# When the tail of a side stage is mixed into the main loop's next step, and the normalisation behind it moves

## The chip, the cores and the metric

The kernel runs on the 8 cores of one Trainium2 chip, each with its own share of the batch; nothing passes between cores. The metric is the device time of one execution, taken on the slowest core, in microseconds (us). Profiles show core 6, the slowest of the profiled execution. The engines are TensorE (PE in the rows; PEld is its loading of weights), VectorE (DVE), ScalarE (ACT), GpSimd (POOL) and SyncE (SP).

## The reference

Six residual sub-layers run one behind the other on x of 16 x 512 x 128. Two of them matter here.

```
x = x + 0.5 * L0_ffn(layernorm(x))        # eight experts, gated ("moe")
x = x + L0_attn(layernorm(x))             # causal attention with a latent ("latent")
x = x + 0.5 * L0_ffn(layernorm(x))        # moe
x = x + 0.5 * L1_ffn(layernorm(x))        # 32 prototypes, the nearest two weighted ("proto")
x = x + L1_attn(layernorm(x))             # causal attention over windows of 16 tokens, 2 windows back, and the first token ("local")
x = x + 0.5 * L1_ffn(layernorm(x))        # proto
```

For each token, `L1_ffn` takes the distances to 32 prototypes, keeps the nearest two with weights w, and sums `A[p] (B[p] x)` over these two, each of rank 16. `L1_attn` takes softmax attention of each query over its window's keys and multiplies by mixed output weights. The kernel takes two such windows at a time: 32 queries, with 64 keys and the first token.

## The kernel before

A core holds two sequences (b = 0 and 1) of 512 x 128 in `x_res`. Each sub-layer is worked out for b = 0 and b = 1 in turn, and the two sequences are staggered: while one goes through a main stage, the other goes through a stage beside it.

**The main loop.** `Local` is the window attention. It runs 16 steps (both sequences, 8 each) and a tail; a step handles a pair of windows, units 2s and 2s + 1. Every step has 16 slots, and each engine runs a program that walks over steps and slots by itself. The tables in the class (`PE_SCORE`, `DVE_MAX`, `ACT_EXP`, `DVE_INVERT`, `POOL_NORMALISE`, `PE_TURN`, ...) say in which slot an engine issues which part. For a pair of windows the parts are: scores on TensorE (L2369 and L2377), row maxima on VectorE (L2122), exponents on ScalarE (L2262), reciprocals of the row sums on VectorE (L2127), the scaling on GpSimd (L2075), and a step later the transposes on TensorE (L2390), their copy `local_pT` (L2048, on ScalarE for an even pair, on VectorE for an odd one), the products with the windows (`attend`, L2408 and L2410) and their copies (L2059). After every second pair TensorE projects 128 tokens out (`project_out`, L2425 and L2427).

**Work beside it.** `Side` holds a list of ticks of another stage. After each slot an engine advances its list in proportion to the slots gone by, of `SIDE[0]` = 86 in all, and `finish()` issues all that is left at once. Beside the first sequence's steps stand the last expert stage and then the prototype stage, both for b = 1: 65 + 64 = 129 ticks over 9 slots of a prologue and the steps from 0 on. Slot 12 of step 4 is the 86th, so there the list is empty by itself. In the kernel before, `side_steps` calls `finish()` at the head of step 4 instead, when the prototype stage stands at its 44th tick. Left are the second to fourth `down` (L640, TensorE), their weighting (L506, VectorE), four `turn` (L652, TensorE) with their copies (L618, ScalarE), the bias product (L688), four `up` (L658), and the addition to x (L512, VectorE).

**The second normalisation.** Sequence b = 1 can enter the window attention once the prototype stage has added to its x. `NORM_STATS` is where VectorE waits for that and takes mean and variance (L133 to L158), `NORM_RSTD` where GpSimd raises the variance to the power -1/2 (L171), `NORM_APPLY` where VectorE scales (L182), `NORM_TURN` where TensorE transposes (L191), `NORM_COPY` where ScalarE copies the result out (L196) and GpSimd adds the output bias to x (L2080), and `NORM_KEYS` where VectorE takes differences for the windows (L2112). The projections of b = 1 (L2344, L2348) start in step 6.

**Order and waiting.** Each engine runs its instructions strictly as they are issued; semaphores pass results between engines. The order on TensorE's list of tasks (`self.jobs`) also sets which of four banks a task gets.

Of the kernel before, what the change touches and what calls it, by code (L numbers as in the profile page):

```python
# [52 lines left out]
class Signal:  # L53


    def __init__(self, nc, name, per=1):
        self.sem, self.per = nc.alloc_semaphore(name), per
# [1840 lines left out]
class Local:  # L1898
# [28 lines left out]
    def __init__(self, nc, m):  # L1927
        self.nc, self.m = nc, m
        s = lambda name, per=1: Signal(nc, "local_" + name, per)
        self.scores, self.mx, self.exp, self.inv = s("scores"), s("row_maxima"), s("probabilities"), s("row_sums_inverted")  # L1930
        self.normed, self.turned, self.z = s("probabilities_normed"), s("probabilities_transposed"), s("z")
        self.back = {True: s("pT_copied_dve"), False: s("pT_copied_act")}
        self.z_sb = {True: s("z_copied_dve"), False: s("z_copied_act")}
        self.projected = {True: s("projections_copied_dve"), False: s("projections_copied_act")}
        self.proj, self.keys, self.first = s("projections", self.NPJ), s("windows_copied", 2), s("first_token_copied")
        self.o, self.added, self.biased, self.cleared = s("attended", NT), s("x_added", NT), s("bias_added"), s("margins_cleared")
        self.summed = s("M1_summed")

        step = self.NORM_STEP
        self.NORM_STATS, self.NORM_RSTD, self.NORM_APPLY = (step, 0), (step, 4), (step, 10)  # L1940
        self.NORM_TURN, self.NORM_COPY, self.NORM_KEYS = (step + 1, 0), (step + 1, 1), (step + 1, 2)
        self.FIRST_PROJECT = (0, step + 2)

        self.jobs = [("norm", 0, 0)] + [("proj", 0, n) for n in range(NC + 1)]
        for step in range(self.STEPS):
            for slot in range(self.SLOTS):
                if slot == self.PE_TURN:
                    self.jobs += self.pairs("turn", step - 1)
                if slot == self.PE_ATTEND:
                    self.jobs += self.attends(step - 1)  # L1950
                if slot == self.PE_OUT:
                    self.jobs += self.outs(step - 2)
                if (step, slot) == self.NORM_TURN:
                    self.jobs.append(("norm", 1, 0))
                self.jobs += self.projections(self.PE_PROJECT, step, slot)
# [103 lines left out]
        return copy(self.zT[:, :, 1 + w * QW:1 + (w + 1) * QW], self.bank(("attend", u, 0)).rearrange("p (h q) -> p h q", q=QW))  # L2059

    def side_steps(self, side, s):
        if s == self.NORM_STATS[0]:
            side.finish()
        if s == self.AFTER:
            side.start(self.m.after_local, self.SIDE[1])

# [37 lines left out]
    def vector(self, dve, side):  # L2104
        nc, m, norm = self.nc, self.m, self.norm

        def windows(b):

            dve.wait_ge(norm.out.sem, norm.out.at(b))
            xnT, kwin = self.xnT[:, b], self.kwin[:, b]  # L2110
            for i in (1, 0):
                nc.vector.tensor_scalar(kwin[:, :, i * QW:(i + 1) * QW], xnT[:, i * QW:i * QW + L].rearrange("p (w k) -> p w k", k=QW),  # L2112
                                               xnT[:, QW - 1:QW], None, ALU.subtract).then_inc(self.keys.sem, 1)

        def project(b, n):
            dve.wait_ge(self.proj.sem, self.proj.at(b, n + 1))
            self.copy_projection(nc.vector.tensor_copy, b, n).then_inc(self.projected[True].sem, 1)

        def maximum(u):
            if u < self.UNITS:  # L2120
                dve.wait_ge(self.scores.sem, self.scores.at(u))
                nc.vector.tensor_reduce(self.nmax[:, u % 4, :], self.scored(u), AX.X, ALU.max, negate=True).then_inc(self.mx.sem, 1)  # L2122

        def invert(u):
            if u < self.UNITS:
                dve.wait_ge(self.exp.sem, self.exp.at(u))
                nc.vector.reciprocal(self.rinv[:, u % 4, :], self.rsum[:, u % 4, :]).then_inc(self.inv.sem, 1)  # L2127

        def copy_back(v):
            if 0 <= v < self.PAIRS and self.by_dve(("turn", v, 0)):  # L2130
                self.wait_for_back(dve, v)
                self.copy_back(nc.vector.tensor_copy, v).then_inc(self.back[True].sem, 1)

        def copy_z(u):
            if 0 <= u < self.UNITS and self.by_dve(("attend", u, 0)):
                self.wait_for_z(dve, u)
                self.copy_z(nc.vector.tensor_copy, u).then_inc(self.z_sb[True].sem, 1)

        def add(outs):
            for job in outs:  # L2140
                _, b, k = job
                dve.wait_ge(self.o.sem, self.o.at(b, k + 1))
                if k == 0:
                    dve.wait_ge(self.biased.sem, self.biased.at(b))
                xk = m.x[:, b * NT + k, :]
                nc.vector.tensor_tensor(xk, xk, self.bank(job)[:, 0:D], ALU.add).then_inc(self.added.sem, 1)
                if b == NB - 1 and 0 < k < NT - 1:

                    dve.wait_ge(self.added.sem, self.added.at(b, k))
                    end.partial(k - 1)  # L2150
# [22 lines left out]
        for s in range(self.STEPS):  # L2173
            self.side_steps(side, s)
            for slot in range(self.SLOTS):
                for i in range(2):
                    if slot == self.DVE_MAX[i]:
                        maximum(2 * s + i)
                for i in range(2):
                    if slot == self.DVE_INVERT[i]:  # L2180
                        invert(2 * s + i)
                if slot == self.DVE_BACK:
                    copy_back(s - 1)
                for i in range(2):
                    if slot == self.DVE_Z[i]:
                        copy_z(2 * (s - 1) + i)
                if slot == self.DVE_ADD:
                    add(self.outs(s - 2))
                if (s, slot) in self.END_STATS:
                    p = self.END_STATS.index((s, slot))  # L2190
                    dve.wait_ge(self.added.sem, self.added.at(NB - 1, NT - 1 + p))
                    end.partial(NT - 2 + p)
                    if p == 0:
                        end.clear()
                    end.sums(p)
                    end.mean_var(p)
                if (s, slot) in self.END_APPLY:
                    end.apply(self.END_APPLY.index((s, slot)))
                if (s, slot) == self.END_NEAR:
                    end.nearness(0)  # L2200
                    end.members(0)
                    end.rank(0)
                    end.make_key(0)
                    end.largest_key(0)
                    end.pair(0)
                if (s, slot) == self.END_WEIGHTS[0]:
                    end.distance_gap(0)
                if (s, slot) == self.END_WEIGHTS[1]:
                    end.weights(0)
                if (s, slot) == self.NORM_STATS:  # L2210
                    dve.wait_ge(m.proto.done.sem, m.proto.done.at(1))
                    norm.vector_stats(dve, 1, 1)
                if (s, slot) == self.NORM_APPLY:
                    norm.vector_apply(dve, 1, 1)
                if (s, slot) == self.NORM_KEYS:
                    windows(1)
                for _, b, n in self.projections(self.DVE_PROJECT, s, slot):
                    if n % 2:
                        project(b, n)
                side.tick()  # L2220
# [454 lines left out]
```

## Time and profile before

| | us |
|---|---|
| median of the three runs shown | 443.88 |
| the three runs | 431.04, 443.88, 447.24 |
| profiled execution, its own time | 435.87 |
| its span on core 6, first to last instruction | 434.3 |
| spans of its eight cores | 427.8 to 434.3 |
| TensorE busy | 375.3 |
| VectorE, ScalarE, GpSimd busy | 225.6, 244.6, 161.0 |

The profiled execution's own time is 1.6 us over its span. The timeline's columns are: start in us, duration in us, engine, line of the kernel, operation, output<-input, shape and count of instructions merged in the row, and in brackets the idle time of the engine ahead of it with what ended it. A row that merges many instructions gives the time from the first one's start to the last one's end; neighbours on TensorE overlap at the edges, so distances are best taken from start to start.

### The profile page before, as it was taken

The numbers are of one execution on the slowest core, as the hardware profiler recorded it, in microseconds if no ns is written. First come the engines' busy times: TensorE is split into PE (matmuls) and PEld (weight loads), VectorE is DVE, ScalarE is ACT, GpSimd is POOL, SyncE is SP. The second block draws the span as 40 slices with busy tenths as digits, with TensorE's granted clock in tenths as the row PEclk, the third lists the DMA queues.
The fourth block names the chain that finished last, engine by engine and source line by source line (L and its number), as shares of the span: only waits on it lengthen the run. The fifth ranks groups of instructions, "written<-read, shape, count | busy, mean of one in ns | idle before, by whom it ended". The sixth has DMA issues, their size and how long they took to land. (4 is left out here: it accounts for less than half of the span.)

```text
span 434.3 us, 11333 instructions; the slowest of 8 cores (427.8 to 434.3 us)
## 1 busy us (share of the span) xinstructions
PE 375.3 (86%) x3612; PEld 279.0 (64%) x3612; DVE 225.6 (52%) x703; ACT 244.6 (56%) x880; POOL 161.0 (37%) x226
## 2 busy tenths in 40 slices
PE   5997899889879988999687497969879999989887
PEld 4485666578556766756564375548468878877566
DVE  2545375654753675556773575465243344355454
ACT  1435678868767777577731125645235655766322
POOL 5540157865444576168550200443021211332110
PEclk9866579999999997799899869986988999999999
DMA  6840312121642541210000000000000000000001
GB/s 175 162 149 24 78 46 57 44 74 27 156 135 51 191 115 39 66 32 3 0 2 2 0 0 2 3 2 2 0 2 2 4 2 2 5 2 2 3 19 31
DMA packets 21321, 18.54 MB, mean 43 GB/s; under 512 B 7824, under 2 KB 16336, under 8 KB 21008
## 3 DMA queue, kind: packets, MB, share of 16 engines
q1 hardware_dynamic: 18384, 13.63, 12.5%
q10 hardware_dynamic: 2880, 4.19, 3.4%
q8 instruction: 31, 0.51, 0.5%
q14 instruction: 26, 0.21, 0.2%
HBM read 7.32 MB, written 2.62 MB: 23 GB/s over the span
## 5 line engine op out<-in xcount | busy, mean ns | idle before, releaser
L1737 POOL TENSOR_TENSOR latent_p<-latent_p,latent_rinv 128x512 f32<-128x512 f32 (+1 forms) x96 | 83.6, 899 | 82.7 <-DVE latent_rinv L1598 82.7
L1679 ACT ACTIVATE latent_p<-bank,latent_nmax 128x128 f32<-128x128 f32 (+3 forms) x128 | 67.4, 539 | 16.4 <-DVE latent_nmax L1593 15.9
L1593 DVE TENSOR_REDUCE latent_nmax<-bank 128x1 f32<-128x384 f32 (+3 forms) x88 | 54.5, 636 | 23.3 <-PE bank L1826 23.1
L1824 PE MATMUL bank<-latent_stack,q_stack 128*128 128x128 f32 (+3 forms) x128 | 53.3, 468 | 12.9 <-ACT latent_p L1679 10.2
L2075 POOL TENSOR_TENSOR local_p<-local_p,local_rinv 128x256 f32<-128x256 f32 x32 | 19.8, 619 | 85.0 <-DVE local_rinv L2127 84.2
L1836 PE MATMUL bank<-ident,latent_p 128*128 128x128 f32 x320 | 46.3, 289 | 4.9 <-POOL latent_p L1737 3.0
L2262 ACT ACTIVATE local_p<-bank,local_nmax 128x65 f32<-128x65 f32 x128 | 38.6, 325 | 11.9 <-DVE local_nmax L2122 11.9
L1687 ACT COPY latent_pT<-bank 128x512 f32<-128x512 f32 x56 | 32.4, 592 | 21.6 <-PE bank L1836 21.0
L1836 PEld LDWEIGHTS bank<-ident,latent_p 128*128 128x128 f32 x320 | 37.7, 150 | 7.8 <-issue 7.5
L1824 PEld LDWEIGHTS bank<-latent_stack,q_stack 128*128 128x128 f32 x128 | 27.2, 215 | 22.9 <-issue 22.6
L402 PE MATMUL bank<-expert_w,moe_xnT 128*128 128x512 f32 x64 | 34.7, 648 | 2.0 <-ACT moe_wT L360 1.1
L2427 PE MATMUL bank<-M,local_zT 128*128 128x128 f32 x256 | 30.3, 277 | 0.0
L1826 PE MATMUL bank<-causal,identb 128*128 128x128 bf16 x128 | 30.3, 244 | 0.0
L2427 PEld LDWEIGHTS bank<-M,local_zT 128*128 128x128 f32 x256 | 29.8, 195 | 0.0
L2059 ACT COPY local_zT<-bank 128x512 f32<-128x512 f32 x32 | 17.4, 600 | 21.4 <-PE bank L2410 21.2
L2262 ACT ACTIVATION_READ_ACCUMULATOR local_p<-bank,local_nmax 128x1 f32 x128 | 27.7, 216 | 0.0
L268 DVE SCALAR_TENSOR_TENSOR x_res<-bank,moe_w,x_res 128x128 f32<-128x128 f32 x64 | 21.3, 347 | 12.0 <-PE bank L402 8.1
L1679 ACT ACTIVATION_READ_ACCUMULATOR latent_p<-bank,latent_nmax 128x1 f32 x128 | 27.4, 214 | 0.0
L1851 PE MATMUL bank<-latent_pT,lat 128*32 128x128 f32 x640 | 24.5, 281 | 1.6 <-ACT latent_pT L1687 0.7
L2410 PE MATMUL bank<-local_pT,xwin 64*128 64x512 f32 (+1 forms) x64 | 20.4, 554 | 3.8 <-DVE local_pT L2048 3.8
L1826 PEld LDWEIGHTS bank<-causal,identb 128*128 128x128 bf16 x128 | 13.2, 103 | 16.2 <-issue 11.8
L1851 PEld LDWEIGHTS bank<-latent_pT,lat 128*32 128x32 f32 x640 | 16.0, 110 | 10.6 <-issue 9.8
(288 smaller groups left out, 747.1 us busy)
## 6 DMA issues: line engine op xcount, KB each, us to landing
q_stack<-q_high SPq DMA_DIRECT2D x56, 64.0 KB, 2.0
q_stack<-q_low SPq DMA_DIRECT2D x56, 64.0 KB, 2.0
Wqk<-in_L_attn_w_qkv SPq DMA_DIRECT2D x2, 512.0 KB
products_per_g<-fold_buf ACTq DMA_DIRECT2D x1, 1024.0 KB, 6.4
rows_per_h<-products_per_g ACTq DMA_DIRECT2D x1, 1024.0 KB, 7.0
products_per_h<-fold_buf ACTq DMA_DIRECT2D x1, 1024.0 KB, 4.6
x_res<-in_L_attn_x_bld SPq DMA_DIRECT2D x2, 256.0 KB, 3.9
expert_w<-in_L_ffn_expert_w SPq DMA_DIRECT2D x1, 512.0 KB, 7.7
```

Of the source, the lines that this page charges most:

```text
L268: nc.vector.scalar_tensor_tensor(xk, self.low_bank(use, k)[:, e * D:(e + 1) * D], w[:, k, e:e + 1], xk, ALU.mult, ALU.add).then_inc(mix.se ...
L402: nc.tensor.matmul(self.high_bank(use, k) if half else self.low_bank(use, k), self.xnT[:, k * P:(k + 1) * P], m.expert_w[:, half * L:(half ...
L1593: nc.vector.tensor_reduce(self.nmax[:, u % 2, j0:j1], self.scored(u, beat), AX.X, ALU.max, negate=True).then_inc(self.mx.sem, 1)
L1679: nc.scalar.activation(self.p[:, u % self.PBUFS, j, 0:n], self.scored(u, beat)[:, j - j0, :], ACT.Exp, bias=self.nmax[:, u % 2, j:j + 1], ...
L1687: nc.scalar.copy(self.pT[:, u % 2, k, :], self.bank(job)).then_inc(self.back[False].sem, 1)
L1737: last = nc.gpsimd.tensor_tensor(pu, pu, bc(self.rinv[:, u % 4, j:j + 2], 2, end - start), ALU.mult)
L1824: nc.tensor.matmul(bank[:, j - j0, :], self.qS[:, (b * NG + g) % 2, j, qb * P:(qb + 1) * P], self.latS[:, b, 0:(qb + 1) * P], start=True, ...
L1826: last = nc.tensor.matmul(bank[:, j - j0, qb * P:(qb + 1) * P], m.identb[:, :], m.causal[:, :], start=False, stop=True, skip_group_check=True)
L1836: last = nc.tensor.transpose(bank[:, j * P:(j + 1) * P], self.p[:, u % self.PBUFS, j, k * P:(k + 1) * P], m.ident[:, :])
L1851: last = nc.tensor.matmul(bank[j * LD:(j + 1) * LD, 0:P], self.lat[:, b, k, :], self.pT[:, u % 2, k, j * P:(j + 1) * P], start=(k == 0), s ...
L2262: last = nc.scalar.activation(self.p[:, v % self.PBUFS, g, u % 2 * KW:(u % 2 + 1) * KW], self.scored(u)[:, g, :], ACT.Exp, bias=self.nmax[ ...
L2427: last = nc.tensor.matmul(bank[:, 0:D], self.zT[:, h, k * P:(k + 1) * P], m.M1[:, h, :], start=False, stop=(h == H - 1))
```

## The change

Two things change in `Local`, and nothing else. First, no engine flushes the side list at the head of step 4; the ticks run on by slots, and VectorE calls `finish()` only where it takes the statistics. Second, the six points of the second normalisation get new places: statistics in step 4 slot 13 instead of 0, the power in slot 14 instead of 4, the scaling in step 5 slot 2 instead of step 4 slot 10, and transposes, copy and window differences in slots 3, 4 and 5 of step 5 instead of 0, 1 and 2.

```diff
@@ Local.__init__
         step = self.NORM_STEP
-        self.NORM_STATS, self.NORM_RSTD, self.NORM_APPLY = (step, 0), (step, 4), (step, 10)
-        self.NORM_TURN, self.NORM_COPY, self.NORM_KEYS = (step + 1, 0), (step + 1, 1), (step + 1, 2)
+        self.NORM_STATS, self.NORM_RSTD, self.NORM_APPLY = (step, 13), (step, 14), (step + 1, 2)
+        self.NORM_TURN, self.NORM_COPY, self.NORM_KEYS = (step + 1, 3), (step + 1, 4), (step + 1, 5)
@@ Local.side_steps
     def side_steps(self, side, s):
-        if s == self.NORM_STATS[0]:
-            side.finish()
         if s == self.AFTER:
             side.start(self.m.after_local, self.SIDE[1])
@@ Local.vector
                 if (s, slot) == self.NORM_STATS:
+                    side.finish()
                     dve.wait_ge(m.proto.done.sem, m.proto.done.at(1))
                     norm.vector_stats(dve, 1, 1)
```

Two lines fewer stand ahead of the functions, so the same instruction has a slightly smaller line number in the changed kernel. The tables below give each engine's instructions in their order, from TensorE's transposed weights (L676) on. Before, on TensorE:

```order
L676 MATMUL bank<-ident,proto_w 128x128
L640 MATMUL bank<-BT,proto_xnT 128x512
L652 MATMUL bank<-ident,proto_hw 128x128 x4
...
L688 MATMUL bank<-proto_b,proto_wT 128x512
L658 MATMUL bank<-AT,proto_hwT 128x128 x4
L652 MATMUL bank<-ident,proto_hw 128x128 x4
L658 MATMUL bank<-AT,proto_hwT 128x128 x12
L2369 MATMUL bank<-window,identb 128x260 x2
L2377 MATMUL bank<-local_qk 32x64 x32
L2390 MATMUL bank<-ident,local_p 128x128 x4
L2410 MATMUL bank<-local_pT,xwin 128x512
```

And in the changed kernel:

```order
L676 MATMUL bank<-ident,proto_w 128x128
L2368 MATMUL bank<-window,identb 128x260 x2
L2376 MATMUL bank<-local_qk 32x64 x32
L2389 MATMUL bank<-ident,local_p 128x128 x4
L640 MATMUL bank<-BT,proto_xnT 128x512
...
L652 MATMUL bank<-ident,proto_hw 128x128 x4
L658 MATMUL bank<-AT,proto_hwT 128x128 x4
L2409 MATMUL bank<-local_pT,xwin 128x512
L2407 MATMUL bank<-local_pT,xwin 128x8x32
L2409 MATMUL bank<-local_pT,xwin 128x8x32
L658 MATMUL bank<-AT,proto_hwT 128x128 x8
```

Scores and transposes of step 4 now stand ahead of the last three `down`, and its `attend` between the second and the third `up`.

On VectorE, from step 3's addition to x on, before:

```order
L2146 TENSOR_TENSOR x_res<-x_res,bank 128x128
L506 TENSOR_TENSOR proto_hw<-bank,proto_w 128x512 x3
L512 TENSOR_TENSOR x_res<-x_res,bank 128x512
L133 BN_STATS local_bn<-x_res 128x6 x4
...
L158 SCALAR_TENSOR_TENSOR local_var_eps<-local_sums 128x4
L2122 TENSOR_REDUCE local_nmax<-bank 128x4
L2048 COPY local_pT<-bank 128x512
L2122 TENSOR_REDUCE local_nmax<-bank 128x4
L182 TENSOR_SCALAR local_xn<-x_res,local_mean,local_rstd 128x128 x4
L2127 RECIPROCAL local_rinv<-local_rsum 128x4 x2
```

And in the changed kernel:

```order
L2048 COPY local_pT<-bank 128x512
L506 TENSOR_TENSOR proto_hw<-bank,proto_w 128x512
L2120 TENSOR_REDUCE local_nmax<-bank 128x4
L512 TENSOR_TENSOR x_res<-x_res,bank 128x512
L2125 RECIPROCAL local_rinv<-local_rsum 128x4
L133 BN_STATS local_bn<-x_res 128x6 x4
...
L158 SCALAR_TENSOR_TENSOR local_var_eps<-local_sums 128x4
L2125 RECIPROCAL local_rinv<-local_rsum 128x4
L182 TENSOR_SCALAR local_xn<-x_res,local_mean,local_rstd 128x128 x4
```

Maxima and the copy `local_pT` moved ahead of the addition; both reciprocals of the step are now behind it, the second also behind the statistics.

On ScalarE, from the copy of the transposed weights on, in the changed kernel (before, the four L618 stood together ahead of all eight exponents):

```order
L614 COPY proto_wT<-bank 128x128
L618 COPY proto_hwT<-bank 128x4x128
L2261 ACTIVATE local_p,local_rsum<-bank,local_nmax 128x65 x4
L618 COPY proto_hwT<-bank 128x4x128
L2261 ACTIVATE local_p,local_rsum<-bank,local_nmax 128x65 x4
L618 COPY proto_hwT<-bank 128x4x128 x2
L2059 COPY local_zT<-bank 128x16x32 x2
```

The third and the fourth copy now stand behind the exponents of the step's second unit.

## Rows read from the trace of the kernel before

**Rows 1.** The page: the span, and part 1, busy time, share and instructions per engine.

```profile
span 434.3 us, 11333 instructions; the slowest of 8 cores (427.8 to 434.3 us)
...
PE 375.3 (86%) x3612; PEld 279.0 (64%) x3612; DVE 225.6 (52%) x703; ACT 244.6 (56%) x880; POOL 161.0 (37%) x226
```

**Rows 2.** Timeline of TensorE, core 6: start, duration, instruction, idle ahead and releaser.

```profile
270.99 1.10 PE L402 MATMUL bank<-expert_w,moe_xnT 128*128 128x512 f32 x2 [1.14 <-ACT moe_wT L360]
...
291.74 1.09 PE L191 MATMUL bank<-ident,proto_xn 128*128 128x128 f32 x4 [3.81 <-DVE proto_xn L182]
...
306.65 1.02 PE L640 MATMUL bank<-BT,proto_xnT 128*128 128x512 f32 x2
308.02 0.63 PE L652 MATMUL bank<-ident,proto_hw 128*128 128x128 f32 x4 [0.35 <-ACT proto_wT L614]
308.62 1.10 PE L640 MATMUL bank<-BT,proto_xnT 128*128 128x512 f32 x2
...
310.73 1.10 PE L640 MATMUL bank<-BT,proto_xnT 128*128 128x512 f32 x2 [0.58 <-DVE proto_hw L506]
...
312.84 1.10 PE L688 MATMUL bank<-proto_b,proto_wT 128*128 128x512 f32 x2 [0.58 <-DVE proto_hw L506]
...
314.67 0.60 PE L652 MATMUL bank<-ident,proto_hw 128*128 128x128 f32 x4
...
317.78 0.39 PE L2369 MATMUL bank<-window,identb 128*128 128x260 bf16 x2
...
318.89 0.66 PE L2390 MATMUL bank<-ident,local_p 128*128 128x128 f32 x4
321.85 1.19 PE L2410 MATMUL bank<-local_pT,xwin 64*128 64x512 f32 x1 [2.31 <-DVE local_pT L2048]
...
332.81 0.40 PE L2369 MATMUL bank<-window,identb 128*128 128x260 bf16 x2
```

**Rows 3.** The same view in a later step: projection, two attends, the next score.

```profile
360.37 0.38 PE L2425 MATMUL bank<-local_M_sum,local_x_const 128*128 128x128 f32 x2
...
364.26 0.69 PE L2410 MATMUL bank<-local_pT,xwin 64*128 64x512 f32 x1
...
365.32 0.40 PE L2369 MATMUL bank<-window,identb 128*128 128x260 bf16 x2
```

**Rows 4.** Timeline of VectorE, core 6, from the stage's addition on.

```profile
318.05 0.69 DVE L512 TENSOR_TENSOR x_res<-x_res,bank 128x512 f32<-128x512 f32 x1 [5.36 <-PE bank L658]
...
320.58 0.16 DVE L158 SCALAR_TENSOR_TENSOR local_var_eps<-local_sums 128x4 f32<-128x4 f32 x1
...
322.07 1.12 DVE L182 TENSOR_SCALAR local_xn<-x_res,local_mean,local_rstd 128x128 f32<-128x128 f32 x4
323.10 0.17 DVE L2127 RECIPROCAL local_rinv<-local_rsum 128x4 f32<-128x4 f32 x1
```

**Rows 5.** Timeline of ScalarE, core 6: the stage's last copy, step 4's exponents.

```profile
315.36 0.58 ACT L618 COPY proto_hwT<-bank 128x512 f32<-128x512 f32 x1 [2.42 <-PE bank L652]
321.20 0.32 ACT L2262 ACTIVATE local_p<-bank,local_nmax 128x65 f32<-128x65 f32 x1 [5.26 <-DVE local_nmax L2122]
...
322.38 0.33 ACT L2262 ACTIVATE local_p<-bank,local_nmax 128x65 f32<-128x65 f32 x1
```

**Rows 6.** Timeline of GpSimd, core 6: the power, then step 4's scalings.

```profile
320.88 1.01 POOL L171 TENSOR_TENSOR local_rstd<-local_var_eps,neg_half 128x4 f32<-128x4 f32 x1 [13.76 <-DVE local_var_eps L158]
323.42 1.31 POOL L2075 TENSOR_TENSOR local_p<-local_p,local_rinv 128x256 f32<-128x256 f32 x2 [1.52 <-DVE local_rinv L2127]
```

**Rows 7.** Windows of core 6: busy time (instructions) per engine, granted clock, DMA.

```profile
290.00:300.00 10.00, 7.91 (x91) 6.14 (x92) 4.74 (x24) 4.61 (x22) 2.20 (x3) 0.54 0.00 0
306.50:317.80 11.30, 9.80 (x60) 6.83 (x59) 2.12 (x4) 3.58 (x7) 0.61 (x1) 1.00 0.01 1
321.80:327.80 6.00, 5.95 (x82) 4.56 (x83) 1.91 (x8) 3.81 (x19) 2.56 (x4) 0.50 0.01 3
332.80:365.30 32.50, 32.31 (x438) 27.15 (x436) 11.24 (x29) 19.36 (x82) 4.94 (x8) 1.00 0.01 2
```

## The prediction

> **What bounds the kernel now.** I read the page first: the span is 434.3 us on core 6, TensorE is busy for 86% of it, no other engine reaches 60% [rows 1]. So TensorE is where a microsecond must appear or vanish. Next I read TensorE's timeline around the edit. Times below are from the span's start on core 6.
>
> Before the change, local step 3 ends with `attend`, and then the rest of the prototype stage is issued in one go: from the second `down` (L640) at 306.65 to step 4's first score matmul (L2369) at 317.78 [rows 2]. That is a chain over three engines: `down` on TensorE, the weighting on VectorE (L506), the next `down`. Its period is 2.11 us (308.62 to 310.73, and 310.73 to 312.84), of which TensorE idles 0.58, twice, and 0.35 once ahead at L652: 1.51 us in all. Then step 4 is short, but its `attend` (L2410) waits 2.31 us for `local_pT`, because VectorE has the stage's addition, the statistics and a maximum ahead of that copy [rows 2, 4]. After that gap the same instructions take about twice as long: that first L2410 1.19 us, where at 364.26 it takes 0.69 [rows 3]; the windows show a granted clock of 0.50, that is 1.2 GHz, from 321.8 to 327.8 and 1.00 (2.4 GHz) in the 11.3 us from 306.5 [rows 7]. Step 6 begins at 332.81.
>
> So the stretch 306.65 to 332.81 is 26.16 us. TensorE idles 1.51 + 2.31 = 3.82. The work that ran at the lower level, a step's two attends, a score, the normalisation's four transposes and four of `local_p` took 5.9 us; at the upper level it is 1.06 (364.26 to 365.32 in [rows 3]) + 1.11 (317.78 to 318.89 in [rows 2]) + 2 x 0.44 = 3.05. So the clock costs 2.9. Work at full speed is 26.16 - 3.82 - 2.9 = 19.4 us, and no order of these instructions can do better than a gain of 6.7 us, 1.5%.
>
> **The change part by part.** No arithmetic is added or removed. What moves is how step 4 mixes with the tail of the stage, and where the second normalisation stands.
>
> *1. Step 4 on TensorE.* Score and the transposes of `local_p` now start at 306.65; the stage's rest follows, with `attend` inside it. I lay it out with the durations of [rows 2]: score 1.11, transposes 0.5, so the second `down` starts at 308.26. It takes 1.02, VectorE's weighting about 0.8 with both hand-overs (a period of 2.04 to 2.11, as before), so the four weightings are done and the bias product (L688) starts at 314.3. Idle in this part: three times 0.67, where turns and a wait alternate. Bias and first `up` take 1.83 (312.84 to 314.67, where L652 is next), to 316.14. The fourth `turn` now needs a copy (L618) that ScalarE issues behind the exponents of unit 9; these need a maximum that VectorE takes only behind the fourth weighting: 314.17, + 0.35 for the maximum, + 1.18 for the exponents (321.20 to 322.38), + 0.58 for the copy [rows 5], + hand-overs = 316.5. TensorE waits 0.43. Then `turn` 0.43, `up` 0.9, attends 1.07, two `up` 1.8: 320.8, result at 320.9. Idle in all: 3 x 0.67 + 0.43 = 2.4, against 1.5 before. The 2.31 ahead of `attend` goes: the copy `local_pT` is ready at 312.7.
>
> *2. What is queued behind VectorE's addition.* The addition (L512) now stands ahead of both reciprocals (L2127) of step 4, and the statistics ahead of the second. It can't begin before 321.04. From the addition to the last of the statistics is 2.53 us (318.05 to 320.58) [rows 4]; with the one reciprocal in between the second starts at 323.73. GpSimd scales `local_p` 0.32 later and takes 0.61 (323.10 on VectorE, then 323.42 and twice 0.6) [rows 4, 6], so the transposes of step 5 (L2390) can start at 324.80. TensorE's score of step 5 ends at 321.88: **a new wait of 2.9 us**.
>
> *3. The normalisation.* GpSimd's power (L171) is now behind that scaling: 324.66 to 325.67 (1.01 us in [rows 6]). VectorE applies it from 325.85 and ends 1.12 later [rows 4], and TensorE's transposes (L191) start at 327.11. Between them and step 5's own TensorE idles **another 1.4 us** after slow transposes (0.87).
>
> *4. Step 5's rest.* L191 0.43, `project_out` 3.89 (360.37 to 364.26), attends 1.06 [rows 3]: step 6 at 332.49 if the clock is at its upper level. ScalarE's transposed copy and the window differences end by 330 us, ahead of the first projection, so they cost nothing; if TensorE came 2.5 us earlier they would be the next wait.
>
> *5. The clock.* Nearest rows: after an idle of 2.31 us it was at the lower level for some 5.8 us; after 3.81 us at 291.74 for some 8 us [rows 2, 7]; after 1.14 us at 270.99 not at all: L402 took 1.10 us for 512 columns, no more than L640 at 310.73 [rows 2]. With 2.9 us of idle I take the lower level from 324.8 on for 5.8 us, to 330.6. What runs before 327.11 is hidden in the wait, so 3.5 us count and cost half: 1.75. The bounds are 0 (it doesn't fall) and 2.9 (8 us). Sum: 332.49 + 1.75 = 334.24, that is **1.4 us later than before**; with the bounds -0.3 to +2.6. The Trainium skill (TensorE: Matmul & The Clock Gate, Why this matters for your kernels) advises "No PE-idle gaps >~3µs between matmul bursts" to keep the clock up. The 2.31 us gap here was under that and the clock fell, so the trace does not follow it. By that rule the new 2.9 us gap would also cost no clock, and the kernel would be 0.3 us faster instead of 1.4 slower.
>
> *6. After step 6.* From 332.8 to 365.3 TensorE is busy at clock 1.00 almost throughout [rows 7], so a shift at step 6 is carried to the end.
>
> **Time.** The profiled execution took 435.87 us (span 434.3 and 1.6 around it): 435.87 + 1.4 = 437.3. The three runs shown are 431.04, 443.88 and 447.24, so it lies below their median, 443.88. I take the middle of these four executions, 439.9, plus 1.4: **441.3 us**.
>
> **Rivals.**
> - *Waits exchanged for waits, lower clock once* (forecast): +0.4 to +2.6. Chance 0.58. For it: the queue behind the addition is plain in the order, and all durations are from the trace.
> - *The clock stays up in step 5*: for it, no row between a harmless 1.14 us and the 2.31 us tells where the cost begins, against it, 2.9 is beyond both. -0.3, or 435.6 against the profiled 435.87. It decides if the row of L2390 in step 5 shows 0.6 us. Chance 0.20. The Trainium skill's sentence quoted above (TensorE: Matmul & The Clock Gate, Why this matters for your kernels) is this rival.
> - *The shift is absorbed later* by short waits after 365 us: 0, 435.9. Chance 0.07. Against it: hardly any idle until there.
> - *The new waits don't appear* (addition and reciprocals earlier than I lay out): down to the floor, -6.7, 429.2. Chance 0.05. It decides if VectorE's addition ends before 318.5, which needs the last `up` before `attend`; the order puts it behind.
> - *Slower: the clock falls inside step 4.* The stage's chain is now stretched from 10 to 14 us with 2.4 us of idle in four pieces. Once at the lower level, some 10 us of work between 308 and 321 would take up to twice as long: +7 to +10, 443 to 446. It decides if a gap in there reaches clearly more than the 1.14 us that did no harm; my largest is 0.67. Chance 0.10.
>
> A measurement of this kernel can tell about 2%, 8.8 us. Only the last reaches it, with the spread between runs added on both sides: faster 0.05, same 0.85, slower 0.10. The range takes the spread of the runs shown (431 to 447) shifted by -0.3 to +2.6 and leaves out the ends: 432 to 449.
>
> **What would show it.** In the profile after: L2390 of step 5 with 2.9 us of idle ahead of it, put down to GpSimd's `local_p`; L191 with about 1.4 behind VectorE's `local_xn`; no wait over 0.5 at L2410 in step 4; a wait of 0.4 at the fourth L652 for ScalarE; window 306 to 321 at clock 1.00; step 6's score 27.6 us after step 4's. If the step 5 waits are under 1 us, part 2 is wrong; if the clock is 0.5 before 320, the last rival holds.

## The result, and the profile after

The changed kernel took 438.63 us (median of four runs, 435.47 to 439.01). Against the kernel before the ratio is 1.0104, with a 95% interval of 1.0064 to 1.0144: **1% slower**, small but clear of noise. A second measurement, in the first experiment, gave 1.008 (1.0045 to 1.0115). Ratios, and the mean spans below, leave out executions in which one die ran at a lower clock throughout.

The page of the changed kernel shows almost nothing: a span 3 us longer, the same instructions and busy times.

```profile
span 437.5 us, 11333 instructions; the slowest of 8 cores (429.8 to 437.5 us)
...
PE 373.5 (85%) x3612; PEld 278.7 (64%) x3612; DVE 225.4 (52%) x703; ACT 244.2 (56%) x880; POOL 161.0 (37%) x226
```

TensorE's timeline on core 4, now the slowest, tells where the time is. It answers to [rows 2]; line numbers are one or two lower, as said with the change.

```profile
307.15 0.39 PE L2368 MATMUL bank<-window,identb 128*128 128x260 bf16 x2
...
308.75 1.02 PE L640 MATMUL bank<-BT,proto_xnT 128*128 128x512 f32 x2
...
310.72 1.10 PE L640 MATMUL bank<-BT,proto_xnT 128*128 128x512 f32 x2 [0.51 <-DVE proto_hw L506]
...
314.94 1.10 PE L688 MATMUL bank<-proto_b,proto_wT 128*128 128x512 f32 x2 [0.58 <-DVE proto_hw L506]
...
317.14 0.63 PE L652 MATMUL bank<-ident,proto_hw 128*128 128x128 f32 x4 [0.21 <-ACT proto_hwT L618]
...
318.59 0.69 PE L2409 MATMUL bank<-local_pT,xwin 64*128 64x512 f32 x1
...
321.54 0.39 PE L2368 MATMUL bank<-window,identb 128*128 128x260 bf16 x2
...
325.52 0.63 PE L2389 MATMUL bank<-ident,local_p 128*128 128x128 f32 x4 [2.81 <-POOL local_p L2073]
327.78 1.09 PE L191 MATMUL bank<-ident,local_xn 128*128 128x128 f32 x4 [1.63 <-DVE local_xn L182]
...
329.09 5.81 PE L2426 MATMUL bank<-M,local_zT 128*128 128x128 f32 x32
...
335.90 0.40 PE L2368 MATMUL bank<-window,identb 128*128 128x260 bf16 x2
```

The wait ahead of `attend` is gone (L2409 has no bracket). In its place stand 2.81 us ahead of step 5's transposes of `local_p` and 1.63 ahead of the normalisation's. Behind them the projection's matmuls took 5.81 us, against 3.74 at the upper clock level. Cores 1, 4 and 6 look like this. On the other five the level had already fallen when the 2.81 us ended: the transposes of `local_p` took 1.08 instead of 0.63 us, and the next wait is so much shorter. Core 0:

```profile
322.08 1.08 PE L2389 MATMUL bank<-ident,local_p 128*128 128x128 f32 x4 [2.81 <-POOL local_p L2073]
324.34 1.09 PE L191 MATMUL bank<-ident,local_xn 128*128 128x128 f32 x4 [1.17 <-DVE local_xn L182]
```

Back on core 4, VectorE and GpSimd show the queue that makes the waits:

```profile
321.81 0.69 DVE L512 TENSOR_TENSOR x_res<-x_res,bank 128x512 f32<-128x512 f32 x1 [6.68 <-PE bank L658]
322.42 0.17 DVE L2125 RECIPROCAL local_rinv<-local_rsum 128x4 f32<-128x4 f32 x1
...
324.34 0.16 DVE L158 SCALAR_TENSOR_TENSOR local_var_eps<-local_sums 128x4 f32<-128x4 f32 x1
324.44 0.18 DVE L2125 RECIPROCAL local_rinv<-local_rsum 128x4 f32<-128x4 f32 x1
```

```profile
324.76 0.61 POOL L2073 TENSOR_TENSOR local_p<-local_p,local_rinv 128x256 f32<-128x256 f32 x1 [1.42 <-DVE local_rinv L2125]
325.34 1.01 POOL L171 TENSOR_TENSOR local_rstd<-local_var_eps,neg_half 128x4 f32<-128x4 f32 x1
```

VectorE stood idle for 6.68 us at the addition, with a reciprocal behind it whose input was ready. The windows of core 4 (columns as in [rows 7]) show the upper level all through step 4. They show a mean of 0.57 from step 5's transposes to 333.5, and in it 0.50 from 326.7 to 333.4:

```profile
307.10:321.50 14.40, 12.53 (x133) 8.85 (x134) 3.34 (x6) 7.15 (x25) 0.53 (x1) 1.00 0.01 2
325.50:333.50 8.00, 6.35 (x31) 6.16 (x32) 3.03 (x10) 3.84 (x20) 2.86 (x4) 0.57 0.01 2
326.70:333.40 6.70, 5.62 (x27) 5.65 (x28) 2.85 (x10) 3.84 (x20) 1.91 (x3) 0.50 0.01 2
335.90:368.40 32.50, 32.31 (x438) 27.14 (x436) 11.24 (x29) 19.36 (x82) 4.93 (x8) 1.00 0.01 2
```

A single core misleads here, since each catches the lower level in another place. So from here on I give means over the eight cores of a profile, from each step's first score matmul to the next one's, in us:

| kernel | step 3 | step 4 | step 5 | 3 to 6 | 6 to the last | ratio to before (95%) |
|---|---|---|---|---|---|---|
| before | 21.18 | 5.96 | 8.55 | 35.69 | 62.13 | 1 |
| the change | 10.05 | 14.39 | 13.97 | 38.40 | 62.13 | 1.0104 (1.0064, 1.0144) |
| the change again | 10.13 | 14.39 | 14.01 | 38.54 | 62.13 | 1.0080 (1.0045, 1.0115) |
| reciprocals first | 10.33 | 14.39 | 12.74 | 37.45 | 62.92 | 1.0074 (1.0043, 1.0105) |
| dummies in step 5 | 9.94 | 14.39 | 11.67 | 35.99 | 62.28 | 1.0041 (1.0008, 1.0075) |
| flush kept, late places | 21.21 | 4.21 | 10.21 | 35.63 | 62.80 | 1.0047 (1.0015, 1.0079) |
| later places | 10.29 | 14.39 | 11.48 | 36.17 | 62.41 | 1.0033 (1.0007, 1.0060) |
| both | 10.32 | 14.39 | 7.05 | 31.76 | 62.18 | 0.9929 (0.9898, 0.9960) |
| before, dummies | 21.39 | 5.23 | 7.70 | 34.32 | 62.16 | 0.9971 (0.9940, 1.0001) |
| both, dummies in step 2 | 10.33 | 14.39 | 7.05 | 31.77 | 62.73 | 0.9935 (0.9903, 0.9966) |
| both, flush kept | 20.83 | 4.22 | 7.70 | 32.76 | 62.19 | 0.9971 (0.9912, 1.0031) |
| both, dummies in steps 2 and 3 | 8.82 | 14.39 | 7.05 | 30.25 | 62.22 | 0.9850 (0.9764, 0.9937) |

Steps count from 0, and the last column but one ends at the last step's score. The times of a row come from one profiled execution. Step 3 lasts 9.94 to 10.33 us in the six mixed rows in which nothing up to it differs, so differences of the stretch carry up to 0.4 us that are not the edit's. Where the clock doesn't fall, a step repeats far better: step 4 to 0.03 us over the cores and kernels.

### The profile page after: what moved, and what is told of

The parts are those of the page before. It is cut to its first block and busy times, and to the rows that moved or that the text cites. A ratio compares the mean times of both kernels' runs of the same rounds, so it can differ in the third digit from the quotient of the medians.

```text
span 437.5 us, 11333 instructions; the slowest of 8 cores (429.8 to 437.5 us)
## 1 busy us (share of the span) xinstructions
PE 373.5 (85%) x3612; PEld 278.7 (64%) x3612; DVE 225.4 (52%) x703; ACT 244.2 (56%) x880; POOL 161.0 (37%) x226
## 5 line engine op out<-in xcount | busy, mean ns | idle before, releaser
L1836 PE MATMUL bank<-ident,latent_p 128*128 128x128 f32 x320 | 45.4, 285 | 4.9 <-POOL latent_p L1737 3.0
L2426 PE MATMUL bank<-M,local_zT 128*128 128x128 f32 x256 | 33.2, 293 | 0.0
L2426 PEld LDWEIGHTS bank<-M,local_zT 128*128 128x128 f32 x256 | 32.7, 211 | 0.0
L2343 PE MATMUL bank<-local_xnT,Wqk 128*128 128x256 f32 x64 | 21.0, 411 | 0.8 <-ACT local_xnT L196 0.8
```

What stands on the lines that cost most here:

```text
L1836: last = nc.tensor.transpose(bank[:, j * P:(j + 1) * P], self.p[:, u % self.PBUFS, j, k * P:(k + 1) * P], m.ident[:, :])
L2343: nc.tensor.matmul(bank[:, 0:self.HALF], m.Wqk1[:, 0, c, :], self.xnT[:, b, tokens], start=True, stop=True)
L2426: last = nc.tensor.matmul(bank[:, 0:D], self.zT[:, h, k * P:(k + 1) * P], m.M1[:, h, :], start=False, stop=(h == H - 1))
```

## The experiments

### The changed kernel again

> The changed kernel once more, to size the difference. In the two profiles the stretch from step 3's first score matmul to step 6's is 35.4 to 35.9 us before (mean of eight cores 35.7) and 37.5 to 39.5 after (38.4): +2.7 us, which is a ratio of 1.006. Theory 'exchange of waits': all of the difference arises there, so the ratio is 1.004 to 1.009. Theory 'something else besides' (the work after step 6, or the spread between cores, adds to it): 1.010 or more, as the first measurement's 1.0104 has it.

1.008, as the exchange of waits has it (1.004 to 1.009), though the interval, 1.0045 to 1.0115, does not shut out 1.010. The stretch is 2.85 us longer than before, the work from step 6 on the same to 0.01 us. The mean span over the cores rose by 3.3 us in this measurement (429.6 to 432.9). So the stretch carries most of it; some 0.5 us I can't place.

### Reciprocals ahead of the addition

```diff
-                    if slot == self.DVE_INVERT[i]:
+                    if slot == (12 if s == self.NORM_STEP else self.DVE_INVERT[i]):
                         invert(2 * s + i)
```

> The changed kernel with both reciprocals of step 4 in slot 12, ahead of the stage's addition. Theory 'queue behind the addition': the wait of 2.8 us at step 5's transposes of local_p disappears, but the wait ahead of the normalisation's transposes grows from 1.6 to about 4.0 us, since these hang on the addition anyway: step 6 comes 0.7 us sooner, stretch 37.7, ratio to before 1.003 to 1.007. Rival 'the two waits add up': removing one removes 2.8 us, stretch 35.6, ratio 1.000. Rival 'clock': one idle of 4 us leaves a longer time at the lower level than two short ones, stretch 38.5 to 39, no gain over the changed kernel.

TensorE's timeline on core 5 shows that the first wait is gone and the second has grown.

```profile
321.72 0.66 PE L2389 MATMUL bank<-ident,local_p 128*128 128x128 f32 x4
...
326.16 1.09 PE L191 MATMUL bank<-ident,local_xn 128*128 128x128 f32 x4 [3.79 <-DVE local_xn L182]
```

L191 comes 5.54 us after the step's first score matmul (320.62) instead of 6.24 (321.54 to 327.78): 0.70 sooner, as laid out. The stretch fell by 0.95. Two waits hang on one addition; they don't add up. The rival that the longer idle costs more clock inside the step fell: step 5 is 1.2 us shorter. But the ratio hardly moved, and the table shows one reason: from step 6 on the kernel lost 0.79 us. On five of eight cores one late step takes 9.4 to 9.5 us instead of 8.2, with the same 1.42 us wait ahead of it, and then a lower level:

```profile
383.77 0.38 PE L2368 MATMUL bank<-window,identb 128*128 128x260 bf16 x1 [1.42 <-ACT local_p L2261]
384.07 1.19 PE L2376 MATMUL bank<-local_qk 64*32 64x64 f32 x64
```

In the changed kernel the same place, behind the same wait, ran at the upper level:

```profile
386.71 0.27 PE L2368 MATMUL bank<-window,identb 128*128 128x260 bf16 x1 [1.43 <-ACT local_p L2261]
386.92 0.86 PE L2376 MATMUL bank<-local_qk 64*32 64x64 f32 x64
```

The ratio, 1.0074, is a little over what was expected, by that loss. So part of a gain can be given back 50 us later. From step 6 on the program is the same, and three cores of this very run kept the upper level behind the same wait. What decides it, the moment at which the wait falls or the idle time long before it, these runs don't show.

### Dummy matmuls in step 5's waits

```diff
-    WARM = (0, 0)
+    WARM = (0, 7)
...
                 bank = take(job)
+                if v == self.NORM_STEP:
+                    keep_warm(nc, m, bank, 12)
                 pe.wait_ge(self.normed.sem, self.normed.at(2 * v + 1))
```

> The changed kernel with dummy matmuls in the two waits of step 5: 12 ahead of the transposes of local_p and 7 ahead of the normalisation's, some 2.6 and 1.5 us of work at the upper level. Waits stay as long; only the clock changes. Theory 'clock carries half': step 5 lasts 11.6 to 12.0 us instead of 13.7 to 14.4, stretch 36.3, ratio to before about 1.001. Rival 'waits alone': step 5 stays at 13.7 or more, ratio as for the changed kernel.

TensorE's timeline on core 0 (edits shift the line numbers a little: L2391 are the transposes of `local_p`, L2428 the projection):

```profile
320.78 2.94 PE L50 MATMUL bank<-ident 128*128 128x128 f32 x24
323.66 0.63 PE L2391 MATMUL bank<-ident,local_p 128*128 128x128 f32 x4
324.13 1.73 PE L50 MATMUL bank<-ident 128*128 128x128 f32 x14
325.92 0.63 PE L191 MATMUL bank<-ident,local_xn 128*128 128x128 f32 x4
...
326.61 3.74 PE L2428 MATMUL bank<-M,local_zT 128*128 128x128 f32 x32
```

The waits last as long, filled with dummies; the projection is back at 3.74 us, and step 5 lasts 11.67 instead of 13.97 on the mean. All eight cores agree to 0.01 us. **The clock's share of the changed kernel's step 5 is 2.3 us.** With it gone the stretch is 0.3 us over the kernel before; the ratio, 1.0041, has the expected 1.001 just inside its interval.

### The flush kept, the normalisation late

```diff
+        if s == self.NORM_STATS[0]:
+            side.finish()
         if s == self.AFTER:
```

> Half of the change: the stage is flushed at the head of step 4 as before, but the second normalisation keeps the changed kernel's later places. Theory 'mixing puts the addition at the end of step 4': with the flush at the head the addition is early, step 4's attend waits about 1.0 us instead of 2.3, step 5's transposes of local_p 1.3, the normalisation's 1.8, and step 6 comes between 1.3 us sooner and 1 us later than before: stretch 34.4 to 36.7, ratio 0.997 to 1.002. Rival 'the later places are the cost': stretch 38 or more, ratio 1.006 or more.

The profile's stretch, 35.63, agrees with the theory (34.4 to 36.7). The ratio does not: 1.0047 is over the expected 1.002, though under what the rival asked for, and its interval (from 1.0015) just reaches 1.002. From step 6 on 0.67 us are lost, as in the run with the reciprocals first, on four of eight cores at the same late step. So the late places alone don't cost the 2.7 us of the change; mixed with the flush removed they do, since only then is the addition at the end of step 4.

### Later places, and both

```diff
-        self.NORM_STATS, self.NORM_RSTD, self.NORM_APPLY = (step, 13), (step, 14), (step + 1, 2)
-        self.NORM_TURN, self.NORM_COPY, self.NORM_KEYS = (step + 1, 3), (step + 1, 4), (step + 1, 5)
+        self.NORM_STATS, self.NORM_RSTD, self.NORM_APPLY = (step, 13), (step, 14), (step + 1, 10)
+        self.NORM_TURN, self.NORM_COPY, self.NORM_KEYS = (step + 1, 12), (step + 1, 12), (step + 2, 0)
```

> The changed kernel with the later parts of the second normalisation moved on: scaling in step 5 slot 10, transposes and copy in slot 12 (behind projection and attend), window differences at the head of step 6. The reciprocals stay behind the addition. Theory: the 2.8 us wait at the transposes of local_p stays, the 1.6 us wait at the normalisation's transposes goes, since the result is there before TensorE asks. Step 5 lasts 9.8 us plus up to 2.5 for the clock, stretch from step 3 to step 6 about 36.4, ratio to before 1.000 to 1.004. Rival: ScalarE or VectorE are held up elsewhere by the later places, and step 6 waits for the exponents or for the window differences: stretch 37.5 or more.

36.17 and 1.0033, as expected: the wait for `local_xn` is gone, the 2.81 us for `local_p` stay, and step 6 is only 0.1 us longer.

The next run has this edit and the reciprocals in slot 12.

> Both: reciprocals ahead of the addition, and the places of the run before. Theory 'two waits on one addition': neither wait is left, and the clock doesn't fall in step 5, which lasts 7.0 us (score 1.1, transposes 0.44, projection 3.9, attends 1.06, normalisation's transposes 0.43); step 6 may gain 0.2 to 0.5 us of wait for the window differences. Stretch 31.5 to 32, ratio to before 0.989 to 0.992. Rival 'mixing the stage costs by itself': step 4's 14.4 us is where the loss is, and no placement behind it brings the kernel under the one before: ratio 0.998 or more.

TensorE's timeline on core 3:

```profile
317.92 0.39 PE L2368 MATMUL bank<-window,identb 128*128 128x260 bf16 x2
319.03 0.66 PE L2389 MATMUL bank<-ident,local_p 128*128 128x128 f32 x4
319.52 0.39 PE L2424 MATMUL bank<-local_M_sum,local_x_const 128*128 128x128 f32 x2
319.75 3.74 PE L2426 MATMUL bank<-M,local_zT 128*128 128x128 f32 x32
...
324.48 0.66 PE L191 MATMUL bank<-ident,local_xn 128*128 128x128 f32 x4
324.97 0.39 PE L2368 MATMUL bank<-window,identb 128*128 128x260 bf16 x2
```

No row has a bracket: step 5 lasts 7.05 us on every core, for 7.0 laid out. The windows of core 3 show the upper level from step 4 to the end of step 5, as it is on all eight, though TensorE idles as often in step 4 as in the changed kernel:

```profile
303.50:317.90 14.40, 12.53 (x133) 8.85 (x134) 3.61 (x8) 7.15 (x25) 1.74 (x3) 1.00 0.01 2
317.90:324.90 7.00, 7.00 (x116) 6.17 (x115) 4.57 (x20) 3.07 (x17) 2.27 (x4) 1.00 0.01 2
```

The kernel is 0.7% faster than the one before and 1.5 to 1.7% faster than the changed one, by which of its two measurements one takes. The stretch lies in the expected range, the ratio 0.001 over it. The rival, that mixing costs by itself, fell.

### What the flush, and the clock, cost in the kernel before

```diff
                 bank = take(job)
+                if u == 2 * self.NORM_STEP - 2:
+                    keep_warm(nc, m, bank, 10)
                 if w % 2 == 0:
```

> The kernel before with 10 dummy matmuls (2.2 us at the upper level) in the 2.3 us wait ahead of step 4's attend. It prices the clock in the kernel before: if its fall behind that wait costs 2.2 us on the mean of the cores, steps 4 and 5 together last 12.3 us instead of 14.5, ratio 0.994 to 0.997. Rival: the level falls for another reason (the time since the last fall, or load) and the dummies change nothing: 14.5 us, ratio 1.000.

Steps 4 and 5 last 12.93 us on every core, instead of 14.51 on the mean: so much, 1.6 us, the clock cost the kernel before behind its 2.31 us wait. I expected 2.2. The difference is a wait that the faster `attend` lays bare, ahead of the second half of step 5's score (core 6, and the same on the others):

```profile
319.89 0.27 PE L2369 MATMUL bank<-window,identb 128*128 128x260 bf16 x1 [0.54 <-ACT local_p L2262]
```

On core 6 the steps fell from 15.03 to 12.93, by 2.1 us, where the prediction had priced the clock at 2.9. The ratio, 0.9971, is not clear of 1.

To price the mixing alone, the placement of the run with both was put on a kernel with the flush (by the same two lines as in the run with the flush kept).

> The placement of the run with both (reciprocals of step 4 in slot 12, scaling in step 5 slot 10, transposes in slot 12, window differences in step 6), but with the stage flushed at the head of step 4 as in the kernel before. It prices the mixing alone. Theory: mixing hides step 4's own wait ahead of attend (1.3 us in the run with the flush and the late places) and keeps the clock up behind it, so the flushed version is 1.2 to 2.7 us longer: stretch from step 3 to step 6 33.0 to 34.5 against 31.8, ratio to before 0.994 to 0.998. Rival: the whole gain is the placement's and mixing brings nothing: stretch 31.8, ratio as in the run with both, 0.990 to 0.995.

32.76 against 31.76 us: mixing is worth 1.0 us in these two profiles once the placement is right, a little under what I expected. The placement is worth the rest, 2.9 us against the kernel before. Step 3, which these edits don't reach, carries some of this: it lasted 20.83 us here and 21.18 to 21.39 in the other three kernels with the flush. Steps 4 and 5 alone make the placement worth 2.6 us (14.51 to 11.92), and with the mean of step 3 over the kernels of each kind mixing is worth 1.5. The ratios, 0.9971 and 0.9929, have intervals that overlap, so only the profiles show the gain of mixing.

### Dummies in steps 2 and 3

```diff
             if t == 12:
+                if use == 1:
+                    pe.wait_ge(m.moe.mix.sem, m.moe.mix.at(3))
+                    keep_warm(nc, m, m.side[0], 17)
                 norm.tensor(pe, use, m.side[0])
```

> The run with both, and in addition 17 dummy matmuls (3.7 us) ahead of the prototype stage's own normalisation transposes in step 2, where TensorE waits 3.8 us for VectorE and the clock then stays low into step 3. Theory: steps 2 and 3 together last 23.0 us in the profile of the changed kernel on the mean of the cores; 2 to 4 us of them are the clock's, so 19 to 21 remain and the ratio to before is 0.980 to 0.986. Rival: steps 2 and 3 are set by the chain over the other engines and the clock costs little there: under 1 us, ratio 0.988 to 0.991.

Not as expected: step 2 got 1.0 us shorter (12.96 to 11.92), step 3 not at all, and two cores lost 1.4 us at a late step. The level fell later instead, in step 3, near two short waits of 1.32 and 0.88 us (core 0):

```profile
293.84 0.46 PE L671 MATMUL bank<-proto_sq,ident 128*128 128x128 f32 x2 [1.32 <-ACT proto_xnT L196]
...
297.01 1.09 PE L2392 MATMUL bank<-ident,local_p 128*128 128x128 f32 x4 [0.88 <-POOL local_p L2076]
...
298.74 5.73 PE L2429 MATMUL bank<-M,local_zT 128*128 128x128 f32 x32
```

On no core had the second wait ended when the level fell. On cores 4 and 7 it had not begun: the score matmuls ahead of it already took 1.19 us on core 4, against 0.86 at the upper level.

```profile
290.59 0.46 PE L671 MATMUL bank<-proto_sq,ident 128*128 128x128 f32 x2 [1.33 <-ACT proto_xnT L196]
...
292.02 1.19 PE L2379 MATMUL bank<-local_qk 64*32 64x64 f32 x64
293.76 1.09 PE L2392 MATMUL bank<-ident,local_p 128*128 128x128 f32 x4 [0.56 <-POOL local_p L2076]
```

Both waits were filled too:

```diff
             elif t == 16:
+                if use == 1:
+                    keep_warm(nc, m, m.side[1], 6)
...
                 bank = take(job)
+                if v == 2:
+                    keep_warm(nc, m, bank, 4)
```

> The run with both and the 17 dummies in step 2, with 6 more ahead of the stage's cross products and 4 more ahead of step 3's transposes of local_p, where TensorE waited 1.3 and 0.9 us in the run before and the clock then fell in step 3 after all. Theory: with all three waits filled the clock stays up, step 3 lasts 8.5 to 9.0 us instead of 10.3, ratio to before 0.988 to 0.991. Rival: the clock falls later again, into step 4, whose waits are 0.5 to 0.6 us each: steps 3 and 4 together stay at 24.7 us and the ratio at 0.993.

TensorE's timeline on core 3, step 3:

```profile
295.53 1.16 PE L50 MATMUL bank<-ident 128*128 128x128 f32 x8
296.52 0.60 PE L2396 MATMUL bank<-ident,local_p 128*128 128x128 f32 x4
...
297.45 3.74 PE L2433 MATMUL bank<-M,local_zT 128*128 128x128 f32 x32
```

Step 3 lasts 8.82 us, as expected, and the stretch 30.22 to 30.29 on the eight cores. The ratio is 0.985, lower than the expected 0.988 to 0.991. It rests on three executions only, so its interval is wide (0.976 to 0.994) and holds the expected values too. Step 2's 1.0 and the stretch's 5.4 us sum to 6.5; the mean span over the cores is 6.2 under the kernel before. This is the fastest version by ratio, span and stretch, though its interval overlaps that of the run with both. Which of the two short waits had to be filled was not tried apart.

## Why the prediction was wrong

The mechanism was right, and the sum of 1.4 us was half of what the stretch grew by. The term that failed is the clock, part 5.

- **Part 1, step 4 mixed** (14.12 us): the profile has 14.39 on all cores, 0.27 longer. The waits stand where they were laid out, 0.51, 0.58, 0.58 and 0.21 for 0.67 (three times) and 0.43, but the work between them was longer. The three rounds of weighting took 6.19 us for 6.04. That was 2.01 a round in the sum, less than the 2.04 to 2.11 it named itself. From the last `turn` to step 5 it took 4.40 for 4.20.
- **Part 2, the queue behind the addition** (2.9 us): 2.81, with the releaser named. Right.
- **Part 3, the normalisation** (1.4 us behind slow transposes): 1.17 behind slow ones, 1.63 behind fast ones. Its transposes start 6.24 us after step 5's score, for 6.34 laid out. Right.
- **Part 4, step 5 without the clock** (332.49 - 320.77 = 11.72 us): 11.67 in the run with dummies. Right.
- **Part 5, the clock: mis-sized twice.** I took the lower level for 5.8 us and 1.75 us of cost; the dummies show 2.3. The 5.8 us were read short: in the kernel before, on the same core 6, the level was at 0.50 for 6.7 us (the row below the list), past the 327.8 at which my window ended, and in the changed kernel for 6.7 us too (326.7 to 333.4 above). And I held the sum against core 6 of the kernel before, whose steps 4 and 5 lasted 15.03 us where the mean is 14.51. That core had paid more to the clock than the mean of the eight, so my sum started 0.5 us too high.
- **Part 6, the shift is carried to the end**: right, 62.13 us in both.

```profile
321.60:328.30 6.70, 6.45 (x85) 5.06 (x86) 2.61 (x10) 4.51 (x21) 2.75 (x4) 0.50 0.01 2
```

The price of 2.9 us for the clock in the kernel before has a slip too: the 5.9 us at the lower level hold 0.43 us of L2425, which the 3.05 at the upper level leave out.

These terms give the difference: 1.43 predicted + 0.27 + 0.55 + 0.52 = 2.8 us; the stretch grew by 2.7. **A second step failed, the size of what can be told**: I wrote that a measurement can tell 2%. The one made has an interval of 0.4% to each side, so 1% stands clear of "no change". The trace's 2.7 us are 0.6%, just under the interval of the first measurement (from 0.64%) and inside that of the second; the rest is open.

The time, 441.3 us, lies 2.7 us over the measured 438.63, and that it came so near is luck: the base of 439.9 was the middle of four executions of which two took 443.88 and 447.24, while the changed kernel's own four all lie between 435.47 and 439.01. A base too high and a rise too small made up for each other. From the profiled 435.87 the forecast was 437.3. The floor of 19.4 us of work held: in the run with both, steps 4 and 5 take 21.44 us with 1.88 of waits, which leaves 19.6.

Of the rivals, the clock that stays up in step 5 fell (0.57 in the windows above), as did the shift absorbed later, the new waits that don't appear (2.81) and the clock falling inside step 4 (1.00). The Trainium skill (TensorE: Matmul & The Clock Gate, Why this matters for your kernels) asks for no idle over about 3 us between bursts. Here the level fell sooner: the lower one followed single waits of 2.81 us (five of eight cores) and 2.31 us (all eight cores of the kernel before), and on two cores of the run with dummies in step 2 one of 1.32 us. The same page of the Trainium skill (HAM oscillation — how this bites in real kernels) tells of a restructured loop as the cure. Here too placement gave more (stretch 38.4 to 31.8 us) than dummies (to 36.0), since it removed the waits as well as what the clock cost behind them.

## What to carry to other kernels

When a side chain is spread over a main step, look at what its last link sits in front of: an addition that must wait for TensorE's last product blocks every short instruction behind it on VectorE, and a reciprocal of 0.17 us that stands behind it made TensorE wait 2.8 us. Put what the main loop needs ahead of the wait, and put TensorE's use of the chain's result behind the longest piece of work that doesn't need it; here both together turned +1% into -0.7%, and either alone did not. Work out such sums on the mean of the cores, not on the slowest, where the clock may fall at another place on each.

## What was not expected of the hardware

- Behind one and the same wait of 1.42 us the clock stayed at its upper level on all cores of one kernel and fell on five of eight of another, which differed only 50 us earlier; that alone moved those cores by 1.3 us. Why on these and not on the others is open.
- Filling one wait of 3.8 us with dummies moved the fall of the clock to behind the next, of 1.32 us; with this one and the next, of 0.88 us, filled too it went, and the eight cores then agreed to 0.1 us in the stretch where before they differed by 0.5, and in the changed kernel by 2.0.
